# Scatter buffers, positions and semaphores doubled by parity of the pair, and the middle turns of a software pipeline written out

**Profiler page.** The page is one execution under the profiler, slowest core; times in us unless marked ns, Lnnn a source line. Parts: engine busy times, 40 slices in busy tenths (PEclk is TensorE's granted clock), DMA queues, the critical chain, the costliest instruction groups (busy, mean ns, idle before and its releaser), DMA issues.

```text
span 1176.8 us, 19402 instructions
## 1 busy us (share of the span) xinstructions
PE 960.9 (82%) x5532; PEld 796.8 (68%) x5532; DVE 860.6 (73%) x1838; ACT 618.2 (53%) x967; POOL 448.7 (38%) x350
## 2 busy tenths in 40 slices
PE   3976997879879787545503999999999999999996
PEld 1434563535445453425303999999999999999996
DVE  2388997878789795847162877777887887778775
ACT  2355662546363543421122666666666666666664
POOL 0000017161434435152462444444445444444444
PEclk8897978887888878656656999999999999999999
DMA  3000103030211202423236667777767767777750
GB/s 105 16 14 1 41 0 94 1 87 8 64 31 40 54 24 57 116 65 90 57 94 186 150 164 170 168 168 172 172 165 152 172 165 172 169 165 169 173 155 2
DMA packets 119682, 119.74 MB, mean 102 GB/s; under 512 B 47175, under 2 KB 98579, under 8 KB 119455
## 3 DMA queue, kind: packets, MB, share of 16 engines
q1 hardware_dynamic: 87135, 93.55, 28.0%
q0 software_dynamic: 32448, 25.01, 12.6%
HBM read 85.52 MB, written 34.31 MB: 102 GB/s over the span
## 4 chain that ended last, share of the span: by engine, by line
PE 52%; DVE 15%; issue 13%; POOL 10%; ACT 6%; DMA 3%; SPq 1%; POOLq 0%; DVEq 0%; ACTq 0%
PE ps L625 22%; PE ps L636 13%; POOL slots L826 9%; PE ps L643 8%; PE ps L466 3%; DMA slots<-rows_s,posu 3%; DVE wkv_cols L920 2%; DVE wkv_cols L927 1%; PE ps L603 1%; PE ps L604 1%; DVE late_cols L958 1%; DVE late_cols L954 1%; DVE st L880 1%; PE ps L532 1%; DVE idx L993 1%
## 5 line engine op out<-in xcount | busy, mean ns | idle before, releaser
L860 POOL DMA_INDIRECT out_rows<-yb,ids x140 | 225.7, 1612 | 298.7 <-DMA out_rows<-yb,ids 236.8
L826 POOL DMA_INDIRECT slots<-rows_s,posu x128 | 183.0, 1430 | 187.4 <-issue 187.4
L625 PE MATMUL ps<-x_hi,w_ahl 128*128 128x256 f32 x1260 | 224.3, 286 | 1.7 <-DVE x_lo L1175 1.6
L625 PEld LDWEIGHTS ps<-x_hi,w_ahl 128*128 128x128 f32 x1260 | 180.0, 191 | 3.3 <-ACT x_hi L774 2.0
L466 PE MATMUL ps<-mixed_cols,late_cols 128*128 128x500 f32 x336 | 158.2, 625 | 21.4 <-DVE mixed_cols L912 20.2
L636 PE MATMUL ps<-w_s,midt_hi 128*128 x840 | 164.9, 345 | 0.0
L636 PEld LDWEIGHTS ps<-w_s,midt_hi 128*128 128x128 f32 x840 | 144.2, 188 | 0.0
L794 ACT ACTIVATE y_lo<-ps,xb 128x192 f32<-128x192 f32 x140 | 59.0, 422 | 158.9 <-PE ps L643 158.9
L1210 DVE SCALAR_TENSOR_TENSOR midt_lo<-ps,midt_hi 128x512 fp32r<-128x512 f32 x210 | 138.1, 685 | 3.1 <-ACT midt_hi L804 0.9
L466 PEld LDWEIGHTS ps<-mixed_cols,late_cols 128*128 128x128 f32 x336 | 67.0, 206 | 104.1 <-issue 88.3
L804 ACT ACTIVATE midt_hi<-ps 128x512 fp32r<-128x512 f32 x210 | 124.0, 590 | 16.4 <-PE ps L625 16.3
(11 more groups left out here) (163 smaller groups left out, 1758.8 us busy)
## 6 DMA issues: line engine op xcount, KB each, us to landing
w_raw<-in_w1a SPq DMA_DIRECT2D x70, 384.0 KB
w_raw<-in_w1b SPq DMA_DIRECT2D x70, 384.0 KB
xb<-slots SPq DMA_DIRECT2D x70, 196.0 KB, 2.5
out_rows<-late_cols SPq DMA_DIRECT2D x8, 750.0 KB
w_s<-in_w SPq DMA_DIRECT2D x8, 576.0 KB, 6.3
xb<-slots SPq DMA_DIRECT2D x70, 64.0 KB, 2.2
late_cols<-in_x SPq DMA_DIRECT2D x9, 390.6 KB
out_rows<-yb,ids POOLq DMA_INDIRECT x140, 4.9
```

What stands on the lines that cost most here:

```text
L625: mm = pe.matmul(dst, w_part, x_part, start=(k == 0), stop=(k == 4))
L826: pool.indirect_dma_start(out=slots, out_offset=bass.IndirectOffsetOnAxis(posu[:, k, g:g + 1], 0), in_=xrow[:, k, g, :], in_offset=None, b ...
L860: pool.indirect_dma_start(out=out, out_offset=bass.IndirectOffsetOnAxis(ids[j % 2][:, q:q + 1], 0), in_=yb[j % 2][:, q, :], in_offset=None ...
```

**Timings so far.**

| what | value |
|---|---|
| time, median of 3 runs (lowest to highest) | 1183.84 us (1183.8 to 1187.28) |
| the profiled execution: its own time, and its span | 1178.7 us, 1176.8 us |
| busy PE / DVE / ACT / POOL, of the span | 960.9 / 860.6 / 618.2 / 448.7 us |
| 240 to 300 us (a stretch of the pipeline): PE / DVE / ACT / POOL busy of 60 us | 50.20 / 49.00 / 26.71 / 25.98 us |
| 540 us to the end (mostly experts): PE / DVE / ACT / POOL busy of 636.8 us | 557.96 / 458.72 / 369.93 / 287.87 us |
| mean granted TensorE clock, share of full speed | 0.876 |

**Task.**

```python
h = tok(x, mel_filters, dct, w_proj, b_proj)                 # frames, DFT power, mel, log, DCT, projection
h = h + attn(layernorm(h), ...)                              # token mix, k/v/r, WKV scan over time, Wo
def ffn(x):                                                  # x = layernorm(h)
    score = relu(x @ Wr1.T + br1) @ Wr2.T + br2
    _, idx = top_k(score, 2)
    w = softmax(where(mask(idx), score, -inf))
    out = 0
    for e in range(8):
        out += w[..., e:e+1] * (relu(x @ W1[e].T + b1[e]) @ W2[e].T + b2[e])
    return out
h = h + ffn(layernorm(h))
```

**Change tried.**

`xrow` gets four copies instead of two, and `posu` two tiles: a pair uses the set of its parity. The two semaphores of the scatter become four, one for each copy and parity, so that `row_norm` and ScalarE's copy for pair o wait for the pairs of the same parity before o, the last of which is pair o-2. The four middle turns are written out instead of a loop. To make room, `x_hi` and `x_lo` of the expert part move into the memory that the first part used, and the memset of two rows of `x_lo` moves from the start to just before the expert part, behind a wait of VectorE for all scatters.

```diff
 WEIGHT, TOKEN = 0, 1
-CONSTS = 14
+CONSTS = 16
...
         rows_out = sem("rows_out")
-        scattered = [sem("scattered_first"), sem("scattered_second")]
+        scattered = [[sem(f"scattered_{k}_{par}") for par in ("even", "odd")] for k in ("first", "second")]
...
-        x_hi, x_lo = (sb(top, f"x_{p}", [128, 2 * BLOCK], R32) for p in ("hi", "lo"))
...
-            rows_s = sb(ctx, "rows_s", [128, 2 * G * ROWLEN])
-            xrow = rows_s[0:ROWS, :].rearrange("q (k g c) -> q k g c", k=2, g=G)
+            rows_s = sb(ctx, "rows_s", [128, 4 * G * ROWLEN])
+            xrow = rows_s[0:ROWS, :].rearrange("q (k g c) -> q k g c", k=4, g=G)
...
             posf = sb(ctx, "posf", [ROWS, 2, G])
-            posu = sb(ctx, "posu", [ROWS, 2, G], U32)
+            posu = [sb(ctx, f"posu{n}", [ROWS, 2, G], U32) for n in range(2)]
...
             y_b2 = sb(ctx, "y_b2", [128, HALVES, C])
+            x_hi, x_lo = (sb(ctx, f"x_{p}", [128, 2 * BLOCK], R32) for p in ("hi", "lo"))
...
                 body(2, 0, "FTKRO")
-                with eng.Fori(0, (PAIRS - 4) // 2) as n:
-                    body(2 * n + 3, 1, "FTKRO")
-                    body(2 * n + 4, 0, "FTKRO")
+                for i in range(3, PAIRS - 1):
+                    body(i, i % 2, "FTKRO")
...
                     for k in range(2):
-                        sp.wait_ge(scattered[k], 16 * G * PAIRS)
+                        for par in range(2):
+                            sp.wait_ge(scattered[k][par], 16 * G * PAIRS // 2)
...
                             after(pe, att_vec, "tails", o)
-                            transposes(xrow[:, 0, :, HEAD:ROWLEN], tails2, att_pe, (3, 4, 5))
+                            transposes(xrow[:, 2 * par, :, HEAD:ROWLEN], tails2, att_pe, (3, 4, 5))
...
                             after(act, att_vec, "norm", o)
-                            wait(act, scattered[1], 16 * G * o)
-                            act.activation(xrow[:, 1, :, HEAD:ROWLEN], xrow[:, 0, :, HEAD:ROWLEN], ACT.Copy).then_inc(att_act.sem, 1)
+                            wait(act, scattered[1][par], 16 * G * (o // 2))
+                            act.activation(xrow[:, 2 * par + 1, :, HEAD:ROWLEN], xrow[:, 2 * par, :, HEAD:ROWLEN], ACT.Copy).then_inc(att_act.sem, 1)
...
                 def _(pool):
-                    def scatter(p):
+                    def scatter(p, par):
...
                                 pool.indirect_dma_start(
-                                    out=slots, out_offset=bass.IndirectOffsetOnAxis(posu[:, k, g:g + 1], 0),
-                                    in_=xrow[:, k, g, :], in_offset=None, bounds_check=SPARE + 127,
-                                    oob_is_err=True, compute_op=ALU.bypass).then_inc(scattered[k], 16)
+                                    out=slots, out_offset=bass.IndirectOffsetOnAxis(posu[par][:, k, g:g + 1], 0),
+                                    in_=xrow[:, 2 * par + k, g, :], in_offset=None, bounds_check=SPARE + 127,
+                                    oob_is_err=True, compute_op=ALU.bypass).then_inc(scattered[k][par], 16)
...
                         if O and not (isinstance(i, int) and i == 2):
-                            scatter(i - 3)
+                            scatter(i - 3, 1 - par)
...
                     each_turn(pool, body)
-                    scatter(PAIRS - 1)
+                    scatter(PAIRS - 1, 1)
                     for k in range(2):
-                        pool.wait_ge(scattered[k], 16 * G * PAIRS)
+                        for par in range(2):
+                            pool.wait_ge(scattered[k][par], 16 * G * PAIRS // 2)
...
-                    def label(p):
+                    def label(p, par):
...
                         after(dve, att_act, "copy", p)
-                        dve.tensor_copy(xrow[:, 0, :, WEIGHT], tmp[:, 3, :]).then_inc(rt_vec.sem, 1)
-                        dve.tensor_tensor(xrow[:, 1, :, WEIGHT], tmp[:, 1, :], tmp[:, 3, :], ALU.mult).then_inc(rt_vec.sem, 1)
-                        for k in range(2):
-                            dve.tensor_copy(xrow[:, k, :, TOKEN], tok_id[:, :])
+                        dve.tensor_copy(xrow[:, 2 * par, :, WEIGHT], tmp[:, 3, :]).then_inc(rt_vec.sem, 1)
+                        dve.tensor_tensor(xrow[:, 2 * par + 1, :, WEIGHT], tmp[:, 1, :], tmp[:, 3, :], ALU.mult).then_inc(rt_vec.sem, 1)
+                        for n in (2 * par, 2 * par + 1):
+                            dve.tensor_copy(xrow[:, n, :, TOKEN], tok_id[:, :])
...
-                    def pick_slots(p):
+                    def pick_slots(p, par):
...
                         done("slot", p)
-                        dve.tensor_copy(posu[:, :, :], posf[:, :, :]).then_inc(rt_vec.sem, 1)
+                        dve.tensor_copy(posu[par][:, :, :], posf[:, :, :]).then_inc(rt_vec.sem, 1)
...
                         if placing:
-                            label(o - 1)
-                            pick_slots(o - 1)
+                            label(o - 1, 1 - par)
+                            pick_slots(o - 1, 1 - par)
...
                         if O:
-                            wait(dve, scattered[0], 16 * G * o)
-                            row_norm(o, xrow[:, 0, :, HEAD:ROWLEN], tails2, mv2, nw2, att_vec, att_act)
+                            wait(dve, scattered[0][par], 16 * G * (o // 2))
+                            row_norm(o, xrow[:, 2 * par, :, HEAD:ROWLEN], tails2, mv2, nw2, att_vec, att_act)
...
                     dve.memset(eps_s[:, 2:3], CEIL).then_inc(consts_set, 1)
-                    for n in range(2):
+                    for n in range(4):
...
                     dve.memset(anew[:, :, 0:1], 0.0).then_inc(consts_set, 1)
-                    dve.memset(x_lo[CB:CB + 2, BLOCK:2 * BLOCK].bitcast(F32), 1.0).then_inc(consts_set, 1)
...
                     each_turn(dve, body)
-                    label(PAIRS - 1)
-                    pick_slots(PAIRS - 1)
+                    label(PAIRS - 1, 1)
+                    pick_slots(PAIRS - 1, 1)
...
                     dve.wait_ge(b2_in, 16)
+                    for k in range(2):
+                        for par in range(2):
+                            dve.wait_ge(scattered[k][par], 16 * G * PAIRS // 2)
+                    dve.memset(x_lo[CB:CB + 2, BLOCK:2 * BLOCK].bitcast(F32), 1.0).then_inc(consts_set, 1)
```

**Outcome.** The kernel now needs 6.1% less time.

| | before | after |
|---|---|---|
| time, median (lowest to highest) | 1183.82 us (1183.34 to 1187.28) | 1112.07 us (1111.12 to 1114.87) |
| the profiled execution: its own time, and its span | 1178.7 us, 1176.8 us | 1111.12 us, 1109.3 us |
| busy PE / DVE / ACT / POOL | 960.9 / 860.6 / 618.2 / 448.7 us | 947.8 / 863.3 / 617.8 / 455.8 us |
| mean granted TensorE clock | 0.876 | 0.902 |

The time fell by 71.75 us; the ratio is 0.9387, with a 95% interval of 0.9371 to 0.9404. The two traces differ by 67.5 us, since the profiled execution of before was about 5 us shorter than its median.

A forecast was written before the change was run, and what follows sets the result against it. The prediction took a dependence loop through the scatter to bound the part of eight pairs. Its sum was 1183.8 - 51 = 1133 us, with 5 us given back if other waits surface or 10 us more if ScalarE's wait was on the path.

The forecast's parts named there:

- The mechanism: Part of eight pairs: with two sets of buffers each wait is for the scatter of two pairs earlier, so both vanish.
- VectorE's 51.4 us off nearly in full: Part of eight pairs: the turn hangs on the normalised rows, so VectorE's seven scatter waits, 51.4 us, come off nearly in full.
- ScalarE's 31.2 us lie mostly behind the same delay and are not added: ScalarE's copy of the second eight: its 31.2 us of waiting add nothing to the gain, since VectorE is the next limit.
- 10 us more: Part of eight pairs: extra gain beyond 51 us if ScalarE's wait was also on the path.
- Writing out four turns I put at zero, within a few us: Four middle turns written out instead of a loop: no change in time, within a few us either way.
- VectorE is the next limit, and a turn of some 58 us is possible: Middle turns, 64.8 us each before: VectorE busy about 49 us in 60 us, so some 58 us is still possible.
- The last two turns gain more than the middle ones: Last two turns of the pairs: larger gain than the middle ones, since nothing else fills VectorE there; no size given.
- The moved memset and the expert part at zero: Extra wait before the memset costs zero, as the block's rows can't be fetched before the last scatter; expert part keeps its time.
- The way to the other side: Loop's removal makes engines fetch new code, scatters collide with VectorE's work; each turn loses 6.8 us again and more: 1190 us.

**Why the prediction was right in kind and too small.**

The forecast was 1133 us, 51 us less than before; measured were 1112.07 us, 71.75 us less. The main cause of these 71.75 us: the single buffer of scatter rows held up each turn by two waits side by side, VectorE's for the first copies and ScalarE's for the second, and doubling both removes both. With the turns written out and only the first copy doubled the kernel took 1183.29 us, with only the second 1164.56 us, with both 1112.07 us, with neither 1175.21 us. So about 63 us belong to the buffers, nearly all of it to the pair of them, and 9.6 us by the medians (5 to 11 by the interval) to writing out the turns. What failed in the forecast is two terms of its sum that were put at nothing: what ScalarE's wait adds, and the writing out.

- **The mechanism held.** The prediction said that both waits should vanish, since the scatter of two pairs earlier had ended most of a turn ago. VectorE's went from 51.4 us to none and ScalarE's from 31.2 us to none.
- **VectorE's 51.4 us off nearly in full: right, under a condition that was not stated.** It comes off only because ScalarE's wait goes too. With the first copy alone doubled VectorE waited for no scatter at all, and the turns were as long as before (63.9 to 64.6 us in the middle, against 63.5 to 67.2 us): ScalarE stood 12 us ahead of its copy, and VectorE then stood for the small activations and exponentials that came behind it.
- **"ScalarE's 31.2 us lie mostly behind the same delay and are not added": this step was mis-sized.** In turns 7 and 8 VectorE, already past its own wait, stood a second time, for the third exponential of the recurrence (ScalarE's L676), which ScalarE computes behind its copy, 8.79 and 8.75 us; after the change it stood 3.14 and 3.13 us. That is 17.54 - 6.27 = 11.27 us on top. The prediction allowed "10 us more" for just this but put it into its range, not into its sum. VectorE's timeline of turns 7 and 8, two rows before and two after:

```profile
468.87 1.72 DVE L940 TENSOR_TENSOR wkv_cols<-wkv_cols 128x1500 f32<-128x1500 f32 x1 [8.79 <-ACT wkv_cols L676]
...
528.46 1.72 DVE L940 TENSOR_TENSOR wkv_cols<-wkv_cols 128x1500 f32<-128x1500 f32 x1 [8.75 <-ACT wkv_cols L676]
...
425.25 1.72 DVE L941 TENSOR_TENSOR wkv_cols<-wkv_cols 128x1500 f32<-128x1500 f32 x1 [3.14 <-ACT wkv_cols L676]
...
472.22 1.72 DVE L941 TENSOR_TENSOR wkv_cols<-wkv_cols 128x1500 f32<-128x1500 f32 x1 [3.13 <-ACT wkv_cols L676]
```

The trace of before had it in view. Its chain of waits in turn 8 (start us, us, what) runs from the scatter's landing through ScalarE's copy and its exponential to VectorE:

```profile
519.95 3.64 DMA slots<-rows_s,posu
523.67 1.48 ACT rows_s L719
...
526.81 1.55 ACT wkv_cols L676
528.46 1.72 DVE wkv_cols L940
```

- **"Writing out four turns I put at zero, within a few us": too small.** Alone it made the kernel 9.6 us faster by the medians (1175.21 against 1184.76). The trace shows 4.2 us of it in one turn, at the loop's return, where VectorE had stood 2.95 us for nothing that another engine released, and under 1 us in each other turn that got shorter. The rest of the 9.6 us is not located.
- **VectorE is the next limit, and a turn of some 58 us is possible: right.** Turns 3 to 6 took 55.6 to 56.6 us, and in each VectorE was without work for only about 3 us (2.80 to 3.18).
- **The last two turns gain more than the middle ones: right.** 14.2 and 10.1 us in turns 8 and 9, against 7.4 to 7.8 us in turns 3, 5 and 6 (turn 4, with the loop's return, 11.6 us).
- **The moved memset and the expert part at zero: right.** From the last pair's positions to the first expert block it took 40.65 us before and 40.34 us after, and the expert blocks 542.55 and 541.91 us.
- **The way to the other side did not come.** Code fetched by the instruction queues was 1.18 MB before and 1.20 MB after. The scatters did collide more with VectorE's work, but lightly: in turns 3 to 9 GpSimd was busy 175.4 us instead of 169.0 us and VectorE 303.7 us instead of 300.9 us.

The sum by VectorE, which carries the turns: between the first and the last pair's positions its marked waits fell from 109.05 to 41.19 us, by 67.86 us, and the stretch by 67.90 us (its work grew by 2.8 us, and its gaps too small to carry a bracket shrank by as much). Of the 67.86 us, 51.43 us were the scatter, 11.27 us the third exponential, 2.95 us the loop's return, and the other 2.2 us small ones, mostly for the token norm's activations behind ScalarE's copy (4.59 us before, 2.64 us after). The forecast of 51 us was the first of these terms alone. TensorE's granted clock in this stretch rose from 0.77 to 0.83, but VectorE's waits for TensorE's results stayed (22.5 us before, 22.2 us after), so the clock is not what shortened the turns. Open is why the other executions of the kernel before took about 5 us longer than the traced one (1183.8 against 1178.7 us), which makes the medians differ by 4 us more than the traces.

**What to carry to other kernels.**

When one buffer is guarded by waits on two engines, price the waits together: take away one in thought and follow what the other engine, which works through its instructions in order, still holds back for the first. Here one of the two alone changed the time by -10.7 or even +8.1 us and both together by -63.1 us. An idle time that seems hidden behind another is no reason to leave it out of the sum where the chain of waits runs through it in some of the turns; and a short loop over long bodies is worth a try written out: here its two passes cost 5 to 11 us.

**What the runs showed of the hardware.**

In these traces a scatter instruction on GpSimd took 1.22 us in most cases, and longer when it met an operation of VectorE with two operands in SBUF, the on-chip memory. After the change, 80 of the 128 scatters began with no such operation under way, some of them during VectorE's work with one operand: 79 took 1.21 to 1.24 us, one 1.40 us. The other 48 took 1.22 to 5.77 us, 1.95 us on average. VectorE's and GpSimd's rows of the same moment after the change:

```profile
249.45 1.70 DVE L1079 TENSOR_TENSOR wkv_cols<-wkv_cols 128x1500 f32<-128x1500 f32 x1
...
249.60 2.64 POOL L826 DMA_INDIRECT slots<-rows_s,posu  x1 [0.30 <-issue]
```

VectorE ends at 251.15 us and the scatter at 252.24 us, 1.09 us later, nearly the length of a whole scatter: it seems to begin its work only when VectorE is done. In the kernel before the same pair ended at 331.49 and 332.57 us, 1.08 us apart. The other way round, VectorE's copy of the tails, which after the change runs earlier among the scatters of the pair before, has a median of 790 ns instead of 428 ns; why it was not stretched before, where a scatter was under way as well, stays open. The Trainium skill, page "SBUF — State Buffer", section "SBUF: two separate sides", says that VectorE and GpSimd share one pair of ports under an exclusive lock, which the one that starts first holds for its whole instruction; a VectorE operation with two inputs in SBUF comes under it only against a GpSimd operation that reads SBUF. The two end times agree with such a lock; that the scatter's instruction reads SBUF while it runs is not shown here.
